# First attention batch spread over the partitions straight from SBUF, and one group fewer spread by TensorE

### Which function is being tuned?

```python
def _L0_ffn_ref(x, positions, scales, value_weight, out_W, out_b):
    diff = x[:, :, None, :] - positions[None, None, :, :]
    distances = jnp.linalg.norm(diff, axis=-1)
    attn = jax.nn.softmax(scales / (distances + 0.1), axis=-1)        # rows x 128
    out = jnp.einsum('btn,btd,nde->bte', attn, x, value_weight)       # 128 matrices of 256 x 256
    return out @ out_W.T + out_b

x = x + _L0_gnn_ref(_layernorm(x), adj, ...)
x = x + _L0_ffn_ref(_layernorm(x)[None], ...)[0]
```

### What does the change do?

Batch 0 of the spread attention now begins with group 5 and holds groups 5 and 6. It is not loaded from `attn_rows`: ScalarE issues six transfers, one for each matrix, each of which reads one row of `attnT` (one partition, 170 numbers, 680 bytes) 128 times and writes it to all 128 partitions. Three are issued after `raise_u(1)`, three after `raise_u(2)`. TensorE spreads groups 1 to 4. The other batches (groups 7 and 8, and so on) load from `attn_rows` as before, the first of them still after `raise_u(3)`; there are 18 of them, where there were 19 transfers, the last of one group.

```diff
-EARLY = 6
+EARLY = 5
@@
+        attn_direct = [sem(f"attn_direct{i}") for i in range(SPAN)]
@@
+        def landed(b):
+            return 16 * (b // SPREAD_SLOTS + (1 if b % SPREAD_SLOTS else 0))
@@
         def _(act):
+            def spread_directly(g):
+
+                for n in range(first(g), first(g + 1)):
+                    begin = (n - first(batch(0)[0])) * R
+                    act.dma_start(attn_bc[:, 0, begin:begin + R], attnT[n:n + 1].unsqueeze(1).broadcast_to([1, P, R]))\
+                       .then_inc(attn_direct[g - EARLY], 16)
+
@@
             for g in range(1, GROUPS):
                 raise_u(g)
 
+                if g <= SPAN:
+                    spread_directly(batch(0)[g - 1])
+
@@
-                if EARLY // 2 <= g < EARLY // 2 + SPREAD_SLOTS:
+                if 3 <= g < 2 + SPREAD_SLOTS:
                     act.wait_ge(attn_stored, 16)
-                    load_attention(act, g - EARLY // 2)
+                    load_attention(act, g - 2)
@@
                     b = (g - EARLY) // SPAN
-                    dve.wait_ge(attn_in[b % SPREAD_SLOTS], 16 * (b // SPREAD_SLOTS + 1))
+                    if b == 0:
+                        dve.wait_ge(attn_direct[g - EARLY], 16 * n)
+                    else:
+                        dve.wait_ge(attn_in[b % SPREAD_SLOTS], landed(b))
```

### What does the profiler show before the change?

How to read it: one execution, slowest core, us unless ns; L and a number is a source line. 1 busy time by engine, 2 the same in 40 slices (tenths; PEclk the granted TensorE clock), 3 DMA queues, 4 the chain that set the end, 5 groups by cost and what they waited for, 6 DMA issues and landing times.

```text
span 191.7 us, 3169 instructions; the slowest of 8 cores (186.1 to 191.7 us)
## 1 busy us (share of the span) xinstructions
PE 176.3 (92%) x1210; PEld 167.9 (88%) x1210; DVE 128.3 (67%) x244; ACT 115.4 (60%) x159; POOL 154.8 (81%) x63
## 2 busy tenths in 40 slices
PE   7589998799978999999999999999889799899992
PEld 7479764699978999999999999999889699889991
DVE  1478588976629995787875577496677676599011
ACT  3253737796626985687693497494864965783000
POOL 2353799799994999999999999999999899993000
PEclk9859999999996999999999999999999999999999
DMA  6999999999998998977997899799999999200001
GB/s 111 271 315 321 312 332 326 333 282 280 239 316 254 300 300 291 317 248 249 314 274 243 305 370 271 253 306 269 361 246 281 366 269 281 85 3 0 0 0 36
DMA packets 10800, 47.58 MB, mean 248 GB/s; under 512 B 1185, under 2 KB 1826, under 8 KB 10786
## 3 DMA queue, kind: packets, MB, share of 16 engines
q1 hardware_dynamic: 7906, 37.64, 60.4%
q10 hardware_dynamic: 2880, 9.75, 19.2%
HBM read 47.13 MB, written 0.26 MB: 247 GB/s over the span
## 4 chain that ended last, share of the span: by engine, by line
PE 60%; DMA 28%; DVE 5%; issue 2%; ACT 2%; SPq 1%; ACTq 0%; DVEq 0%
PE ps L820 34%; DMA v_raw<-V 18%; PE ps L822 14%; DMA attn_bc<-attn_rows 6%; PE ps L716 4%; DMA v_raw<-adj_T 4%; ACT u_parts L405 1%; DVE ps L651 1%; PE ps L812 1%; PE ps L774 1%; DVE ps L605 1%; PE ps L769 1%; PE ps L803 1%; DVE u_parts L660 1%; PE ps L873 1%
## 5 line engine op out<-in xcount | busy, mean ns | idle before, releaser
L369 POOL TENSOR_TENSOR v_low<-v_raw,v_hi 128x1536 fp32r<-128x1536 f32 x42 | 145.5, 3500 | 6.5 <-ACT v_hi L383 6.2
L820 PE MATMUL ps<-u_parts,v_hi 128*128 128x340 f32 x504 | 137.8, 355 | 5.8 <-DVE u_parts L660 5.7
L822 PE MATMUL ps<-u_parts,v_low 128*128 128x170 f32 x504 | 122.1, 242 | 0.0
L820 PEld LDWEIGHTS ps<-u_parts,v_hi 128*128 128x128 f32 x504 | 95.6, 190 | 7.2 <-issue 6.2
L822 PEld LDWEIGHTS ps<-u_parts,v_low 128*128 128x128 f32 x504 | 97.2, 193 | 0.0
L383 ACT ACTIVATE v_hi<-v_raw 128x1536 fp32r<-128x1536 f32 x41 | 61.0, 1490 | 25.9 <-DMA v_raw<-V 25.8
L660 DVE TENSOR_TENSOR u_parts<-ps,u_parts 128x510 fp32r<-128x510 f32 x84 | 53.8, 682 | 32.3 <-ACT u_parts L405 31.6
L405 ACT ACTIVATE u_parts<-ps 128x510 fp32r<-128x510 f32 x84 | 45.5, 594 | 18.3 <-DVE ps L651 9.1
L651 DVE TENSOR_TENSOR ps<-attn_bc,ps 128x510 f32<-128x510 f32 x74 | 47.2, 685 | 3.4 <-DMA attn_bc<-attn_rows 3.4
L716 PE MATMUL ps<-v_raw 128*128 128x170 f32 x44 | 8.6, 358 | 0.9 <-DVE v_raw L526 0.9
L716 PEld LDWEIGHTS ps<-v_raw 128*128 128x128 f32 x44 | 8.1, 231 | 1.0 <-issue 1.0
(11 more groups left out here) (97 smaller groups left out, 80.7 us busy)
## 6 DMA issues: line engine op xcount, KB each, us to landing
v_raw<-V SPq DMA_DIRECT2D x42, 768.0 KB, 26.1
attn_bc<-attn_rows ACTq DMA_DIRECT2D x18, 510.0 KB, 11.4
v_raw<-x SPq DMA_DIRECT2D x3, 384.0 KB, 8.8
v_raw<-W_nb_parts SPq DMA_DIRECT2D x1, 513.0 KB, 5.8
v_raw<-W_self_parts SPq DMA_DIRECT2D x1, 513.0 KB, 10.7
v_raw<-V SPq DMA_DIRECT2D x1, 512.0 KB, 14.8
v_raw<-adj_T SPq DMA_DIRECT2D x1, 510.0 KB, 10.2
v_raw<-adj_T SPq DMA_DIRECT2D x1, 425.0 KB, 8.2
```

The costliest lines, as they stand in the source:

```text
L369: nc.gpsimd.tensor_tensor(v_lo[:, g % LOW_SLOTS, 0:n].rearrange("p n k e -> p n (k e)"), v_raw[:, g % LOW_SLOTS, 0:n], v_hi[:, g % HIGH_SL ...
L820: nc.tensor.matmul(o_bank[e][:, 0:2 * R], v_hi[:, high, i, k, cols], parts.rearrange("p a r -> p (a r)"), start=begins, stop=False)
L822: return nc.tensor.matmul(o_bank[e][:, R:2 * R], v_lo[:, low, i, k, cols], parts[:, 0], start=False, stop=ends)
```

### What were the times without the change?

| | before |
|---|---|
| median of the runs | 193.08 us (193.04 to 193.28) |
| profiled execution, its own time | 193.46 us |
| span of its slowest core (core 5) | 191.7 us |
| spans of the eight cores | 186.1 to 191.7 us |
| busy, share of the span | PE 92%, POOL 81%, DVE 67%, ACT 60% |
| DMA | 10800 packets, 47.58 MB |

### Did it help?

The edit cost 2.2% of the run time.

| | before | after |
|---|---|---|
| median of the runs | 193.18 us (193.04 to 194.23) | 197.72 us (196.78 to 199.04) |
| ratio | | 1.022, 95% interval 1.018 to 1.027 |
| spans of the eight cores, profiled execution | 186.1 to 191.7 us | 192.4 to 195.9 us |
| median of the eight | 190.5 us | 194.9 us |

The changed kernel is slower by 4.5 us, outside the forecast range. Experiments that ran on a chip whose cores 0 to 3 had a lower clock in nearly every execution, of the kernel before too, are compared by cores 4 to 7 alone, as the median span of these four cores, then the median over the executions in which they kept their clock; the kernel before has 190.5 us there.

The account below looks back on a forecast made before the run. The prediction took the last load of V, with DMA engines wholly busy at 289 GB/s, to bound the end: 193.1 - 0 + 0.9 = 194.0 us, put at 193.8 us for cores whose chain avoids V; range 190.3 to 197.3 us.

Parts of the forecast that it names:

- a wait like the one removed: VectorE's wait for the first batch of attention, 3.39 us before; six short transfers landing late might leave a similar one.
- the slack before the last load: Slack in the chain before the last load of V, said to absorb most of a wait from late transfers.
- the loop, which was to run 2 to 4 us earlier: Loop of groups, from the first attention batch on: without VectorE's wait and TensorE's spread of group 5, some 2 to 4 us earlier.
- The price of a short packet: On the attention queue, 0.20 us a packet; for 768 packets, as a bound, 9.6 us of all DMA engines.
- The 192 packets: Load of one group fewer from HBM: about 192 packets' worth of bytes saved, 2.4 us of all engines.
- The added 0.9 us of bytes: DMA engines: direct transfers add 510 KB, one group fewer saves 255 KB; the net 255 KB cost 0.9 us at 289 GB/s.
- an earlier loop is worth little at the end: At the last V load: little gain expected, 0 in the sum; otherwise 3.4 us nearly whole, time 190 us (faster: 0.37).
- Giving up TensorE's spread of group 5: TensorE in the loop of groups: this spread goes along with the wait, part of the 2 to 4 us gained.

### Why was the prediction wrong?

The time forecast was 193.8 us (190.3 to 197.3); it is 197.72 us, before 193.18 us. That the change costs time was held likeliest (0.48), but for bytes that were added to the stream of V; it came out so for another reason.

- **The main cause.** The six transfers bring the first batch as 768 packets of 680 bytes, on average 48 on each DMA engine. The engines alternate packet for packet between attention and V: from 44 to 52 us the changed kernel moved 442 packets of attention and 440 of V on one core, so each short packet waits out a packet of V of 0.23 to 0.28 us. Group 6 lands at 60.6 us and the loads queued behind at 65.2 and 71.8 us; VectorE waits 12.9 us in four places, where it waited 3.4 us. Brought in one transfer of 128 packets of 4080 bytes, the batch was there by 51.8 us on cores 4 to 7, and hardly any time was lost there (191.3 us against 190.5 us); in two transfers instead of six, but still in 768 packets, group 6 came at 62.8 to 65.5 us. With each partition reading its own numbers instead of one partition's, the kernel stays as slow (197.3 us, the kernel before beside it 191.7 us) and the transfers take as long (14.4 to 15.4 us, against 14.9 to 15.4 us). With a third of V in groups 8 to 20 they take 9.5 to 10.1 us, with both 3.7 to 4.4 us: reading one partition is a second limit, which the stream of V all but covers.
- **The step that failed: late transfers would leave "a wait like the one removed", mostly absorbed.** The prediction named the late landing as a risk and set it at nothing in the sum, since "the slack before the last load would absorb most of it". Both sizes were wrong. The waits of VectorE are 12.9 us, not some 3.4 us, and the loop, which was to run 2 to 4 us earlier, comes 7.9 us later to the mark (where TensorE adds the sums of group 0, right after group 8). The slack is 3.5 us: from the mark to the end TensorE needs 117 us without a wait, and took 120.8 us before. The difference, 4.4 us, is what the spans show. Part of the loss is TensorE's clock: after it had stood 4.71 us, it was granted 0.66 of full speed from 60 to 70 us (0.66 to 0.83 on the eight cores, in the kernel before 0.83 to 1.00).
- **The price of a short packet was taken in the wrong coin.** It was bounded by the time for which a packet of that queue keeps an engine, 0.20 us, a mean over mostly long packets, as work added to the whole stream. From 44 to 52 us that time is 0.03 us; what a packet costs there is its turn, and it is paid by the queue that it stands in. Later, from 54 to 56 us, it is 0.19 us, near the bound, but the stream no longer set the end. The 192 packets that were taken off for the group saved are not on record either: the queue counts 144 for each transfer, one transfer fewer from HBM and six more from SBUF (2880 packets before, 3600 after). The Trainium skill, "DMA: Bandwidth & Descriptors", section "Queues, rings and completion order", says that an engine goes round the queues that have work, a whole packet at a time. The trace agrees in its own packets, 195 to 193 and 247 to 247.
- **The added 0.9 us of bytes did not show.** It was to lengthen the stream of V, which was to set the end. In the changed kernel the stream no longer sets it: ScalarE waits 1.9 us for V instead of 25.8 us, and TensorE works through from 73.8 us to the tail.
- **Not refuted, but hardly tested: an earlier loop is worth little at the end.** With the first batch in one transfer of 128 packets, the mark came at 67.7 us, in the kernel before at 68.5 us, and nothing of this reached the end: cores 4 to 7 took 191.3 us, before 190.5 us, and ScalarE waited 29 to 32 us for V. No run with all of the work made the loop 2 to 4 us earlier.
- **Giving up TensorE's spread of group 5 has a price of its own,** which the prediction took for a gain of the loop. With that alone, the first batch loaded from HBM as before, cores 4 to 7 took 194.7 us instead of 190.5 us: the load lands near 56 us and is wanted at 50 us. With the direct transfers alone, for groups 6 and 7, they took 195.4 us, and reached the mark at 76.9 us, the whole change at 77.2 us. So beside the late transfers giving up group 5 adds little, and the two prices do not add up.

What stays open: why six such transfers that read HBM instead of SBUF came later (59 and 70 us against 52.5 and 60.6 us), on another chip; and why the packets from one partition are 0.03 us long up to 52 us and 0.19 us after 54 us.

### What carries over to other kernels?

Count the packets that each queue puts on an engine, not the bytes, when a transfer must land beside a stream that never pauses: here the 24 packets of 680 bytes that group 6 has on each engine on average took 8 us. And before a slack is trusted, measure it in the trace, as the time from one mark in the work to the end, against the same stretch on a core whose TensorE does not stand (in the kernel before 117.2 us on core 0, 120.8 us in the median).

### What did the runs show of the hardware?

- Short packets take turns with long ones one for one: on the eight cores 419 to 470 packets of attention from 44 to 52 us, and as many of V within 4. That a load of V landed in 17.2 us, and in 26.1 us before, is not shown to come from it: with the loop late at the mark (73.6 us) and the batch loaded in long packets it took 21.1 to 23.6 us on cores 4 to 7, where the kernel before had 26.1 to 27.2 us.
- Reading one partition 128 times has a limit of its own. Without the stream, from 44 to 48 us, it let through 48 packets a microsecond, 0.22 us each, against 228 a microsecond, 0.03 us each, where every partition reads its own beside a light stream. Beside the whole stream it showed late, 0.19 us each from 54 to 56 us, and cost the kernel no time that the runs show. The Trainium skill, "DMA: Bandwidth & Descriptors", section "Why small descriptors are slow (HBM only)", holds transfers from SBUF to SBUF free of the penalty that small descriptors have with HBM. For spread sources the trace agrees (0.03 us a packet of 680 bytes); for one partition it does not (0.22 us), and there the measurement decides. Beside the stream of V group 6 came at 60.6 us from SBUF all the same, as its packets waited for their turns.
